# Routed expert layer behind a 16-chunk pipeline: ranking pairs shifted by one chunk, and a first group of two tiles that passes alone

### Which function is being tuned?

```python
def _layernorm(x, axis=-1, eps=1e-05):
    m = jnp.mean(x, axis=axis, keepdims=True)
    v = jnp.var(x, axis=axis, keepdims=True)
    return (x - m) / jnp.sqrt(v + eps)
...
        x = x + linear_attention(x, Wq, bq, Wk, bk, Wv, bv, Wo, bo)
        x = layer_norm(x, g1, beta1)
        y = jax.nn.relu(x @ W1 + b1) @ W2 + b2
        return layer_norm(x + y, g2, beta2)
...
        return jnp.tanh(h + bias)
...
        att = jnp.einsum('bthd,btgd->bthg', q, k) / jnp.sqrt(jnp.float32(Dh))
        att = jax.nn.softmax(att, axis=-1)
        out = jnp.einsum('bthg,btgd->bthd', att, v)
        out = out.reshape(B, T, D)
        return out @ Wout + bout
...
        logits = xf @ Wg + bg
        gates = jax.nn.softmax(logits, axis=-1)
        idx = jnp.argmax(gates, axis=-1)
        h = jax.nn.gelu(jnp.einsum('th,ehi->tei', xf, W1) + b1, approximate=False)
        y = jnp.einsum('tei,eih->teh', h, W2) + b2
        out = jnp.take_along_axis(y, idx[:, None, None], axis=1)[:, 0, :]
        return out.reshape(B, S, Hd)
    x = L0_attn_x
    x = _layernorm(x + _L0_attn_ref(x, ...), axis=-1)
    x = _layernorm(x + _L0_ffn_ref(x, ...), axis=-1)
    x = _layernorm(x + _L1_attn_ref(x, ...), axis=-1)
    x = _layernorm(x + _L1_ffn_ref(x, ...), axis=-1)
    return x
```

### What does the change do?

Chunk 0 is ranked alone, then chunks 1 and 2, 3 and 4, up to 13 and 14, and chunk 15 alone; before, the pairs were 0 and 1, up to 14 and 15. `rank_mm` moves from the middle of TensorE's next step to the end of the step that made the gates, and `places` from the middle of VectorE's step to an early place in it. A table of 71 slots replaces the one of 72, in groups of 2, then 17 times 4, then 1. SyncE reads the row numbers of the first group before it waits for the scatters. TensorE takes the first group through both layers before it begins layer 1 of the second, and GpSimd raises the first group's variances to the power -0.5 in one instruction, where VectorE makes this root in the other groups by eleven small ones. The rest follows: sizes and counts by group, and halves of the pair buffers swapped.

```diff
-SLOTS = 72
-GROUPS = SLOTS // TILES
+
+SLOTS = 71
+
+GROUP_TILES = [2] + 17 * [TILES] + [1]
+GROUPS = len(GROUP_TILES)
+GROUP_FIRST = [sum(GROUP_TILES[:g]) for g in range(GROUPS)]
...
+def ranked_pair(c, chunks):
+
+    if c % 2 and c != chunks - 1:
+        return None
+    return (c + 1) // 2, range(TILES if c == 0 else 0, TILES if c % 2 else PAIR)
...
+            def row_numbers(g):
+                _, rows_at = nc.values_load_multi_w_load_instructions(
+                    slot_row[0:1, slots_of(g)], engines=[sp.engine], min_val=0, max_val=EXPERTS * REGION - P)
+                return rows_at
+
+            def load_rows(g, rows_at):
                 b = g % Y_BUFS
-                _, rows_at = nc.values_load_multi_w_load_instructions(
-                    slot_row[0:1, g * TILES:(g + 1) * TILES], engines=[sp.engine],
-                    min_val=0, max_val=EXPERTS * REGION - P)
                 if g >= Y_BUFS:
                     sp.wait_ge(yT_psum, g - Y_BUFS + 1)
                     sp.wait_ge(out_row_ready, g - Y_BUFS + 1)
-                for j in range(TILES):
+                for j in range(GROUP_TILES[g]):
                     sp.dma_start(y[:, b, j, :], routed[bass.ds(rows_at[j], P), :]).then_inc(y_in[b], 16)
 
             sp.wait_ge(rows_ready, 1)
+            rows_at = row_numbers(0)
             for i in range(4):
                 sp.wait_ge(scattered[i], 16 * TILES * chunks // 4)
-            for g in range(GROUPS):
-                load_rows(g)
+            load_rows(0, rows_at)
+            for g in range(1, GROUPS):
+                load_rows(g, row_numbers(g))
...
-                if not st.runs(LAG_RANK) or st.chunk(LAG_RANK) % 2 == 0:
-                    return
-                pe.wait_ge(chosen_ready, st.chunk(LAG_RANK) // 2 + 1)
+                if not st.runs(LAG_GATE) or not ranked_pair(st.chunk(LAG_GATE), chunks):
+                    return
+                k, of = ranked_pair(st.chunk(LAG_GATE), chunks)
+                n, picks = len(of), chosen[:, of[0] * EXPERTS:]
+                pe.wait_ge(chosen_ready, k + 1)
                 pe.wait_ge(kv_ready, st.done(LAG_IN, 1) // 2)
-                if st.chunk(LAG_RANK) >= 2:
-                    pe.wait_ge(rank_read, st.chunk(LAG_RANK) // 2)
-                mm(rank_bank[:, 0:PAIR * EXPERTS], before_bf[:], chosen[:], start=True)
-                for d in range(1, PAIR + 1):
-                    last = mm(rank_bank[:, d * EXPERTS:], ones_bf[:, 0:P], chosen[:, 0:(PAIR + 1 - d) * EXPERTS],
-                              stop=d == PAIR)
+                if k >= 1:
+                    pe.wait_ge(rank_read, k)
+                mm(rank_bank[:, 0:n * EXPERTS], before_bf[:], picks[:, 0:n * EXPERTS], start=True)
+                for d in range(1, n + 1):
+                    last = mm(rank_bank[:, d * EXPERTS:(n + 1) * EXPERTS], ones_bf[:, 0:P],
+                              picks[:, 0:(n + 1 - d) * EXPERTS], stop=d == n)
                 last.then_inc(rank_psum, 1)
...
                 linear_attn(st)
-                rank_mm(st)
                 o_sums(st, 1)
...
                 mlp_out(st, 1)
                 mlp_out(st, 2)
+                rank_mm(st)
...
             pe.wait_ge(skips_ready, 1)
             yT_mm(0)
-            for g in range(GROUPS):
+            layer1(0)
+            yT_mm(1)
+            hT_mm(0)
+
+            layer2(0)
+            layer1(1)
+            yT_mm(2)
+            hT_mm(1)
+            for g in range(2, GROUPS):
                 layer1(g)
                 if g + 1 < GROUPS:
                     yT_mm(g + 1)
-                if g >= 1:
-                    layer2(g - 1)
+                layer2(g - 1)
...
-                if c >= 2:
-                    act.wait_ge(chosen_ready, c // 2)
-                half = c % 2 * TILES
+                if c >= 1:
+                    act.wait_ge(chosen_ready, (c + 1) // 2)
...
+            gelu_act(0)
+            gelu_act(1)
+            result_act(0)
+            for g in range(2, GROUPS):
                 gelu_act(g)
-                if g >= 2:
+                if g >= 3:
                     result_act(g - 2)
...
             def places(st):
 
-                if not st.runs(LAG_RANK) or st.chunk(LAG_RANK) % 2 == 0:
-                    return
-                k = st.chunk(LAG_RANK) // 2
-                shape = [P, PAIR, EXPERTS]
+                if not st.runs(LAG_GATE) or not ranked_pair(st.chunk(LAG_GATE), chunks):
+                    return
+                k, of = ranked_pair(st.chunk(LAG_GATE), chunks)
+                n = len(of)
+                shape = [P, n, EXPERTS]
+                of = slice(of[0], of[-1] + 1)
                 dve.wait_ge(rank_psum, k + 1)
                 if k >= 1:
                     dve.wait_ge(rank_read, k)
-                place = rank_bank[:, 0:PAIR * EXPERTS].rearrange("p (j e) -> p j e", e=EXPERTS)
+                place = rank_bank[:, 0:n * EXPERTS].rearrange("p (j e) -> p j e", e=EXPERTS)
                 dve.tensor_tensor(place, place, base[:].unsqueeze(1).broadcast_to(shape), ALU.add).then_inc(place_step, 1)
                 dve.wait_ge(place_step, 2 * k + 1)
-                dve.tensor_tensor(owned[:], place, chosen[:].rearrange("p (j e) -> p j e", e=EXPERTS),
+                dve.tensor_tensor(owned[:, of, :], place, chosen_by_tile[:, of, :],
                                   ALU.mult).then_inc(place_step, 1)
-                dve.tensor_tensor(base[:], base[:], rank_bank[:, PAIR * EXPERTS:], ALU.add).then_inc(rank_read, 1)
+                dve.tensor_tensor(base[:], base[:], rank_bank[:, n * EXPERTS:(n + 1) * EXPERTS], ALU.add
+                                  ).then_inc(rank_read, 1)
                 dve.wait_ge(place_step, 2 * k + 2)
                 if k == 0:
                     dve.wait_ge(ids_set, 5)
                 elif k >= 2:
-                    for half in range(2):
-                        dve.wait_ge(scattered[2 * (k % 2) + half], 16 * TILES * (k // 2))
+
+                    for c in range(max(0, 2 * k - 5), 2 * k - 3):
+                        dve.wait_ge(scattered[c % 4], 16 * TILES * (c // 4 + 1))
                 with nc.allow_low_precision(reason="row numbers are whole and below 2 ** 24"):
-                    dve.tensor_reduce(dest[k % 2][:], owned[:], AX.X, ALU.add).then_inc(dest_ready, 1)
+                    dve.tensor_reduce(dest[k % 2][:, of], owned[:, of, :], AX.X, ALU.add).then_inc(dest_ready, 1)
 
             def body(st):
                 heads_qk(st.back(), 3)
                 heads_scores(st.back(), 2)
                 heads_scores(st.back(), 3)
+                places(st.back())
...
                 heads_qk(st, 1)
-                places(st)
                 heads_scores(st, 0)
...
-                k = 6 + g % 2
-                done, n = root_step[g % 2], 12 * (g // 2)
+                k, n_of = 6 + g % 2, slice(0, GROUP_TILES[g])
+                done, n = root_step[g % 2], 12 * (g // 2) - (11 if g and g % 2 == 0 else 0)
                 dve.wait_ge(moments_ready[k], g // 2 + 1)
                 if g >= 2:
                     dve.wait_ge(result_normed, g - 1)
-                dve.tensor_scalar(var_eps[k][:], mean_var[k][:, :, 1], EPS_LN, None, ALU.add).then_inc(done, 1)
+                dve.tensor_scalar(var_eps[k][:, n_of], mean_var[k][:, n_of, 1], EPS_LN, None, ALU.add).then_inc(done, 1)
+                if g == 0:
+
+                    dve.wait_ge(first_root, 1)
+                    dve.scalar_tensor_tensor(shift[k][:, n_of], mean_var[k][:, n_of, 0], -1.0, rstd[k][:, n_of], ALU.mult,
+                                             ALU.mult).then_inc(shift_ready[k], 1)
+                    return
...
             dve.wait_ge(skips_ready, 1)
             yT_copy(0)
-            for g in range(GROUPS):
+            out_rows(0)
+            yT_copy(1)
+            ghT_copy(0)
+            result_stats(0)
+            result_scale(0)
+            yT_copy(2)
+            ghT_copy(1)
+            out_rows(1)
+            for g in range(2, GROUPS):
                 if g + 1 < GROUPS:
                     yT_copy(g + 1)
-                if g >= 1:
-                    result_stats(g - 1)
+                result_stats(g - 1)
                 ghT_copy(g)
-                if g >= 1:
-                    result_scale(g - 1)
+                result_scale(g - 1)
                 out_rows(g)
             result_stats(GROUPS - 1)
             result_scale(GROUPS - 1)
...
-                pool.wait_ge(dest_ready, c // 2 + 1)
-                for j in range(TILES):
-                    at = c % 2 * TILES + j
+                pool.wait_ge(dest_ready, (c + 1) // 2 + 1)
+                for j in range(TILES):
+                    at = (c + 1) % 2 * TILES + j
                     pool.indirect_dma_start(
-                        routed, bass.IndirectOffsetOnAxis(ap=dest[c // 2 % 2][:, at:at + 1], axis=0),
```

(57 more changed lines are left out.)

45 lines of the change are left out of this document (23 added, 22 removed).

### Where does the old version spend its time?

How to read it: one execution, slowest core, us unless ns; L and a number is a source line. 1 busy time by engine, 2 the same in 40 slices (tenths; PEclk the granted TensorE clock), 3 DMA queues, 4 the chain that set the end, 5 groups by cost and what they waited for, 6 DMA issues and landing times.

```text
span 729.8 us, 14487 instructions
## 1 busy us (share of the span) xinstructions
PE 610.2 (84%) x4443; PEld 519.8 (71%) x4443; DVE 587.8 (81%) x1298; ACT 463.1 (63%) x1598; POOL 540.4 (74%) x553
## 2 busy tenths in 40 slices
PE   4686899999999999999999999999855714987850
PEld 2554668889888898989889888877744613876740
DVE  5303599999999999999999999999989351799990
ACT  3247777887878888887887878778653120344330
POOL 5002267969789899998989999899998861377774
PEclk9889999999999999999999999999988865999995
DMA  5100000000010101001010100000000012233310
GB/s 163 60 29 30 2 29 31 1 30 1 30 34 12 46 1 45 30 16 41 5 46 1 45 20 13 30 1 17 5 11 16 12 38 63 74 109 96 103 53 22
DMA packets 22035, 25.71 MB, mean 35 GB/s; under 512 B 4560, under 2 KB 15275, under 8 KB 21960
## 3 DMA queue, kind: packets, MB, share of 16 engines
q1 hardware_dynamic: 16840, 14.08, 6.5%
q0 software_dynamic: 5120, 10.70, 4.5%
HBM read 15.68 MB, written 9.58 MB: 35 GB/s over the span
## 4 chain that ended last, share of the span: by engine, by line
PE 56%; POOL 17%; DVE 13%; issue 7%; ACT 4%; DMA 1%; SPq 0%; POOLq 0%; DVEq 0%; ACTq 0%
PE bank L448 38%; PE bank L452 18%; POOL pv L1599 9%; POOL routed L1635 3%; POOL rstd L1569 2%; DVE stats L1483 2%; DVE pv L1463 1%; DVE qk L1477 1%; DVE root_sq L1509 1%; DVE root_fix L1511 1%; POOL out L1648 1%; DMA ew<-in_L_ffn_W 1%; DVE root L1513 1%; DVE mean_var L1487 1%; ACT x L851 1%
## 5 line engine op out<-in xcount | busy, mean ns | idle before, releaser
L1599 POOL TENSOR_TENSOR pv<-prob_e,v_tok 128x512 f32<-128x512 f32 x256 | 290.3, 1168 | 21.8 <-ACT prob_e L981 21.5
L1569 POOL TENSOR_TENSOR rstd<-var_eps,minus_half 128x4 f32<-128x4 f32 x80 | 82.0, 1026 | 89.3 <-ACT var_eps L819 89.3
L1270 DVE TENSOR_TENSOR qk<-bank,q_tok 128x2048 f32<-128x2048 f32 x64 | 143.4, 2280 | 2.8 <-ACT v_tok L971 2.8
L1282 DVE TENSOR_REDUCE score<-qk 128x256 f32<-128x2048 f32 x64 | 143.0, 2276 | 0.0
L452 PE MATMUL bank<-ident,pv 128*128 128x128 f32 x1096 | 136.7, 277 | 5.1 <-POOL pv L1599 4.3
L452 PEld LDWEIGHTS bank<-ident,pv 128*128 128x128 f32 x1096 | 124.4, 144 | 12.5 <-POOL pv L1599 6.3
L1648 POOL DMA_INDIRECT out<-pv,out_row x72 | 70.5, 979 | 47.9 <-ACT pv L1086 30.3
L1635 POOL DMA_INDIRECT routed<-x,dest x64 | 63.7, 995 | 20.0 <-issue 17.2
L448 PE MATMUL bank<-bias,ones_bf 128*128 128x512 bf16 (+2 forms) x160 | 55.2, 345 | 13.3 <-DVE oT L1329 4.6
L448 PE MATMUL bank<-x1T,w 128*128 128x512 f32 x128 | 62.5, 614 | 2.7 <-ACT x1T L935 2.7
L448 PE MATMUL bank<-w,hT 128*128 128x128 f32 x512 | 63.0, 276 | 1.1 <-ACT hT L942 1.1
(11 more groups left out here) (239 smaller groups left out, 1430.1 us busy)
## 6 DMA issues: line engine op xcount, KB each, us to landing
y<-routed SPq DMA_DIRECT2D x72, 66.0 KB
xT<-in_L_attn_x SPq DMA_DIRECT2D x16, 256.0 KB, 2.6
x_tok<-in_x_rows SPq DMA_DIRECT2D x16, 256.0 KB, 2.9
out<-pv,out_row POOLq DMA_INDIRECT x72
ew<-in_L_ffn_W POOLq DMA_DIRECT2D x2, 512.0 KB, 5.7
routed<-x,dest POOLq DMA_INDIRECT x64, 2.3
routed<-zero_rows SPq DMA_DIRECT2D x1, 528.0 KB, 4.0
w<-in_L_attn_W POOLq DMA_DIRECT2D x2, 256.0 KB, 3.1
```

What stands on the lines that cost most here:

```text
L1270: dve.tensor_tensor(qk[j % 2][:].rearrange("p (h g d) -> p h g d", h=HEADS, g=HEADS), k_view.unsqueeze(1).broadcast_to([P, HEADS, HEADS, HD]),
L1282: dve.tensor_reduce(score[:, j, :], qk[j % 2][:].rearrange("p (a d) -> p a d", d=HD), AX.X, ALU.add).then_inc(score_ready, 1)
L1569: pool.tensor_tensor(rstd[k][:], var_eps[k][:], minus_half[:], ALU.pow).then_inc(rstd_ready[k], 1)
L1599: last = pool.tensor_tensor(pv[j][:, part * quarter * P:(part + 1) * quarter * P] .rearrange("p (g h d) -> p g h d", g=quarter, h=HEADS), ...
```

### What were the times without the change?

| what | before |
|---|---|
| median of 3 runs | 733.01 us (732.5 to 733.84) |
| the profiled execution's own time | 731.54 us |
| its span in the trace | 729.8 us |
| busy: PE, DVE, POOL, ACT | 610.2, 587.8, 540.4, 463.1 us |
| scatters to the table (line 1635) | 64, 995 ns each |
| stores to the output (line 1648) | 72, 979 ns each |

### Faster or slower?

About level: a run takes 0.35% less time than it did.

The changed kernel takes 730.35 us (median; 727.65 to 733.75) beside 733.85 us (731.53 to 736.24) for the kernel before: ratio 0.9965, 95% interval 0.9948 to 0.9981, which is 2.6 us less; the whole interval lies below 1. The ratio is not the quotient of the two medians, which lie 3.5 us apart.

The account below looks back on a forecast made before the run. TensorE was taken to bound the first phase and GpSimd's gapless stores the second. 733.0 - 3.85 (three stores fewer) + 0.6 (rank and waits) = 729.8 us, range 727.4 to 732.3.

Parts of the forecast that it names:

- What sets the pace: First phase: TensorE, busy 278.24 of 280 us; second phase: GpSimd's 72 gapless stores, one each 1.283 us; VectorE keeps up.
- The rank in the first phase: First phase: one more rank is computed and `places` may wait for TensorE at the step's end; 0.6 us added.
- the strongest way to a slower kernel: First phase: VectorE's rank makes `k_tok` late, stopping TensorE 0.8 us eight times, 6.4 us; 735.6 us; chance of slower 0.10.
- The start of the second phase: Between phases: scatters end 2.6 us earlier, row numbers read ahead 1.3, first group complete 1.1 sooner; TensorE starts some 5 earlier.
- The first group's passage: Second phase: first group's layer 2 ahead of second's layer 1 costs 4 to 5 us; second group's stores begin at 630.5, ±1.5.
- Three stores fewer in the stream: End of second phase: two stores already done and one slot gone leave 69 instead of 72, saving 3 x 1.283 = 3.85 us.

### Why was the prediction right, and where its sum was not?

The main cause of the gain is the shifted ranking. GpSimd writes chunk 14's rows while chunk 15 is ranked, so the second phase begins earlier: with the shifted pairs alone the kernel took 729.44 us beside 732.87 (0.9953). The new second phase alone, with its groups of 2, 4 and 1, took 732.79 us beside 732.87 (0.9997). The time of the whole change (730.35 us; 729.8 was forecast, in a range of 727.4 to 732.3) and the direction came out as forecast; the reason given for the size did not. Times behind the gates count from ScalarE's copy of the last chunk's gates, in one profiled execution of each kernel; a kernel's stream begins with the first store from which on the stores follow without a gap.

- **What sets the pace.** The forecast said that TensorE does so in the first phase and GpSimd's stores in the second. Both held: TensorE was busy for 277.85 of 280 us, and 69 stores followed each other, one each 1.278 us, so VectorE kept up with them, as the forecast said.
- **The rank in the first phase.** 0.6 us were set aside for the one rank more and its waits, and the strongest way to a slower kernel was 6.4 us of such waits. ScalarE copies the transposed tokens of each chunk (`x4T`) ahead of its gates. Up to the 14th of the 16 copies all eight kernels of this study with the shifted pairs are 0.3 to 0.5 us behind the kernel before, so the size was about right, and nothing of the 6.4 us came. But up to the last copy the changed kernel takes 450.9 us instead of 449.0, and the eight take 448.8 to 450.9; the two with the old pairs take 449.0 and 448.7. The forecast has no term for this. It goes along with TensorE's granted clock, 0.66 from 580 to 590 us in the changed kernel and 0.93 before; whether the shifted pairs bring the lower clock isn't shown. It agrees with this that the shifted pairs alone gave 4.72 us behind the gates but 3.4 us of the whole time.
- **The start of the second phase.** 5 us earlier were forecast for TensorE's first transposes, from scatters that end sooner, row numbers read ahead and a first group of two; behind the last gate copy they came 5.5 us earlier (15.10 and 20.61 us). This held: the 2.59 us gap in the scatters closed (each scatter waits 0.30 us), and the first row load came 4.2 us sooner.
- **The first group's passage: the step that failed.** The first group goes through both layers before the second one begins its first. The forecast put 4 to 5 us on that, which would have let the second group's stores begin level with the first group's of before, within 1.5 us. From the first transposes to these stores it took 26.74 us instead of 19.07, so 7.67 us more, and the stores began 2.16 us later. What it left out is a side effect of the group of two: all later groups read their four row numbers and weight offsets two columns off, and such a read took a median of 0.88 us on SyncE and 1.01 on TensorE instead of 0.30 and 0.38. With two unused columns in front of the tables the reads took 0.30 and 0.35 us and the 26.74 us fell to 22.94, 3.87 above 19.07: what is left of the passage costs a little less than was forecast. Of the 3.8 us, 1.6 are the reads and the issue behind them on the chain of waits. The rest goes along with TensorE's clock, which rose from 1.2 GHz between 620 and 624 us with the two columns and only after 627 us without them; whether the reads caused that too isn't shown.
- **The sum.** Three stores fewer in the stream, 3.85 us, were to be the gain. With the slightly shorter period the stream was 4.21 us shorter (86.91 us instead of 91.12). The later second group took 2.16 of it back; behind the gates 2.05 us were left (130.80 - 128.75), and the 2.6 us of the whole times agree with that within their interval (1.4 to 3.8). That 730.35 us lies so near to 729.8 is in part luck: a passage about 3 us dearer than forecast was offset only in part by a start 0.5 us earlier than forecast and a shorter store period, and the forecast's range was 2.4 us to either side.
- **What the forecast didn't ask.** It weighed the whole change against the kernel before and never the earlier start by itself. With the shifted pairs, the 71 slots and the row numbers read ahead, but groups of four in the old order, the stores start 33.84 us after the gates and 71 follow: 726.47 us beside 732.87 (0.9924). Against that, two stores out of the way (2.56 us) are bought with a stream that starts 8.0 us later (41.84 - 33.84).

What stays open is how much of the passage's cost is the clock. That a later rise can go along with some 2 us is seen where the second phase is the same: with the shifted pairs alone, the stretch from the first transposes to the first store took 17.14 us, with the clock up within 7 us of them, and in the kernel before 19.07 us, with the clock up after 11. Idle matmuls in the pause were to tell the rest, but the clock fell back before the rows landed, and the last store stayed where it was (129.44 us behind the gates, and 128.75 without them).

### What carries over to other kernels?

Where a stream of equal pieces on one engine ends the kernel, count from when it runs without a gap: a few pieces sent ahead are worth only their own length, and are lost if they put off the rest. Price each part of a change against the change without it, not only against the kernel before. And when a table is cut into groups for register reads, keep the cuts at whole multiples of the read, or pad the table so that they are; here that was seen for reads of four values.

### What did the runs show of the hardware?

- A read of four 32-bit table values into registers took a median of 0.30 us on SyncE and 0.34 to 0.38 us on TensorE's queue where the group begins at column 0, 4, 8 of the table, and 0.87 to 0.88 and 1.0 to 1.07 us at column 2, 6, 10; two columns of padding brought it back. The Trainium skill, page "DMA: Bandwidth & Descriptors", section "Latency and other measured facts", gives about 600 ns as the floor of a `tensor_load`. The traces here differ: 0.30 us is the usual time of four values, and the measurement decides.
- With 22 idle matmuls of 512 columns behind the last rank, TensorE's granted clock stood at 2.4 GHz in the pause between the phases, and after 4.27 us without a matmul it was at 1.2 GHz again. The Trainium skill, page "TensorE: Matmul & The Clock Gate", section "What's actually happening", says that the throttled clock is the default state and activity releases it; the trace agrees, with 0.95 from 600 to 604 us and 0.50 from 604 to 608.
